# A four-layer decoder on one core: the convolutions of its delta section moved from VectorE to TensorE

## The chip, the cores and the metric

One core of one Trainium2 chip (trn2). The metric is the device time of one execution in microseconds (us). Engines: TensorE (PE in the rows, PEld its weight loads), VectorE (DVE), ScalarE (ACT), GpSimd (POOL), SyncE (SP).

## The reference

A decoder of four layers with a pre-norm in front of every section, over 32 sequences of 128 tokens with 128 features, all float32. Layer 0 is delta attention, cross attention, gated FFN; layer 1 attention, mixer, experts; layer 2 attention, cross attention, experts; layer 3 a Mamba block, cross attention, experts. The change is in the delta section. Cut to what matters (H = 4 heads of 32 features):

```python
q, k, v = (silu(causal_conv4(h @ W, taps)) for ...)      # a filter of 4 taps per channel
beta = sigmoid(h @ Wb)
delta = delta_rule_chunkwise(q / |q|, k / |k|, v, beta)  # the whole recurrence, a triangular inverse by doubling
local = causal_conv(v, local_w)                          # 7 taps per channel
mid = causal_conv(v, mid_w)                              # 25 taps per channel
feats = mean and variance of each of local, mid, delta, v per head, 6 mean products of pairs   # 14 per head
p = softmax(mlp([h, feats])) * 0.96 + 0.01               # four weights per head and token
y = norm(norm(p0*local + p1*mid + p2*delta + p3*v)) @ Wo
x = x + y
```

## The kernel before

Two streams (`stream(u)`, L622) each take 8 groups of G = 2 sequences through all twelve sections, one half round apart. Every engine has one in-order queue. Each section is a tuple of generators, one per engine (`pe_f`, `act_f`, `dve_f`, `pool_f`), that `yield` at their steps. `in_turns` (L2563) walks both streams' generators in an order written out by hand of a planner, the strings `TURNS` and `END_TURNS` (L65): "0" or "1" is the next step of that stream, and "w" (for TensorE) issues one `warm` matmul (L2555, bf16, 128x256, at L2560), whose result nobody reads. The strings before have 1193 "w" for an iteration of the loop and 1308 for the end.

The program has a first stretch (stream 1's delta, cross, FFN and L1 attention, with the loading of weights), a loop of three iterations of two rounds for both streams, an end stretch, and the last experts. There are 16 delta sections: 1 in the first stretch, 4 in each iteration, 3 in the end stretch. PSUM's 8 banks form one ring for both streams (`Psum`, L304): `open` takes the next bank in TensorE's order and waits until it is emptied; `hold=True` keeps a bank out of the ring until it is closed.

The delta section (`delta`, L1869), arrays being 128 channels x 256 columns (2 sequences x 128 tokens) unless said otherwise:

- TensorE projects q, k, v (L1938, one float32 matmul each) and beta; ScalarE copies the three into padded tiles (L2090).
- VectorE makes the filters tap by tap (`tap`, L2192): the first tap of each by a tensor_scalar (L2199), each further one by a scalar_tensor_tensor (L2196). For q, k, v 4 taps; then 7 of `local` and 25 of `mid`, the latter in two partial sums that L2254 adds. That is 38 of L2196 and 6 of L2199. 18 of the `mid` taps stand between the evictions of the score matrices (L2250).
- ScalarE applies SiLU (L2101) and squares (L2105); TensorE sums the squares per head (L1947); GpSimd raises them to -1/2, both in one instruction (L2374); TensorE spreads them (L1956); VectorE scales q and k (L2239).
- TensorE forms the score matrices (L1967), transposes local, mid, v*beta and v to token order (L1976) and inverts the triangular blocks in levels of small matmuls (L1984, 32x32 tiles); ScalarE and VectorE evict. In level 2 VectorE also reduces the products that GpSimd formed from the token-order arrays (L2267, L2270).
- After the recurrence VectorE builds the 14 features (L2292 to L2309: products, reductions, three copies, five small operations), TensorE transposes them and runs the router (L2043 to L2066), and softmax, mixing, norm and output projection follow. VectorE makes a copy (L2320) for ordering alone.

The context of a group (norm, transposes and masks: `ctx_pe` L728, `ctx_act`, `ctx_dve`, `ctx_pool`) is worked after the delta section, ahead of the cross attention (L2482 to L2484).

Of the kernel before, what the change touches and what calls it, by code (L numbers as in the profile page):

```python
# [20 lines left out]
U32 = mybir.dt.uint32  # L21
# [5 lines left out]
G = 2  # L27
STREAMS = 2
# [25 lines left out]
SCRATCH = 9888  # L54

VALUE_ROWS = [DH * (NI * j + i) + e for i in range(NI) for j in range(NJ) for e in range(DH)]
SECTIONS = ["L0_delta", "L0_cross", "L0_ffn", "L1_attn", "L1_mix", "L1_moe", "L2_attn", "L2_cross", "L2_moe",
# [8 lines left out]
    ("1100wwwwwwwwwwwwwwww1ww0101000wwwwwwwwwwwww1wwww111101wwwwwwwwwwwwwwwwwwwwwwwwwwwwwwwwwwww011wwwwwwwwwwwwww"  # L66
     "wwww101110111101wwww1110111111011111110wwww1wwwwwwwww1111www0111111110011000101011011010101001011wwwww1wwww"
     "wwwwwwwwwwwwww0w01010www1000w010www10011011110011111111110101111001www011001wwwwwwwwwwww1wwww10www010001001"
     "w111111w1111w111111w111101w0110ww010wwwwwwwwwwwwwww0www1wwww10111011100wwwww1111111011111111101110111111110"
     "011001001001ww1010111000010101011101111111011w0101w0001111wwwww01011wwwwwww11111101ww00wwwwwww01010101ww010"  # L70
     "001wwwwwww0101100100111011001011w0111011000011101wwwwwwwwwwwwwwwwwww111001www01101wwwwwwwwwwwwwwwww0wwww010"
     "11001010101wwwwwwwwww00110ww01001001101wwwwww01010010100011010101001000111010000010010100001000000000000011"
     "0www0110wwwwwwwww0111101111001111www11001w1001000ww1001000010000w000000wwwwwwwwww010wwwwwwwwwwwwwwwwwwww0ww"
     "ww010110101000000w0010000wwwwwwwwwwwwwww01000www000010011www00wwwwwww1wwwwwwwwwww01w00000010wwwwwww1w000000"
     "0000000101011110011000011100000011000000101001101110011001010000100000011w010111w11www010000010wwwwwwwwwwww"
     "wwwwww000000110w11010wwwwwwwwwwww00010100000wwwwwwwwwwwwwwwwwwwwwwwwwwwwwww10001000010wwwwwwwwwwwwwwwwww011"
     "000wwwwwwwwwwwwwwwwwwwwwwww1000100000wwwwwwwww1www00100ww001000000wwwwwwwwwwwwwwwwww00010ww1www100110011100"
     "001010010wwwww010110w110110wwww01wwwwwww01101wwwwwwwwwwwwwwwwwwwww0ww10011100001001000001010101000wwww110ww"
     "wwwwww10111110111101111101w111111wwwwww10100001www1wwww110wwwwwwwwwwwwwwwwwwwwwwwwwww1wwww111011110wwwwwwww"
     "wwwwwwwwwwwwwwwwwwwwwwww1110111011wwwwww01wwww11110111101111111110111111110ww00011101110010110110111110www1"  # L80
     "1ww10010wwwwwwwwwwwwww0w001000w10100ww0wwwww10ww0111110110111111111010111101100ww1100wwwwwwwwwwww1wwww10www"
     "010001001w111111w1111w111111w1111011001wwww010wwwwwwwwwwwwwww0www1wwww101wwwwww01101101www11111110111111111"
     "011110111100111111000010011111000111101001011010101110111w0101w00011111ww0110wwwwwwwww1111110wwwww010wwwww0"
     "1101001100100100101w01000110111001011100www0101101wwwww011110wwwwwwwwwwwwwwwww10111w0w1101wwwwwwwwwwwwwwwww"
     "wwwww01www001101001010wwwwwwwwwwwwwwwwww010010w1101000110www1wwww001100010010110ww00101000110101000110w0101"
     "001000010000000000001w001w0wwwww1010wwww011111011011111www11010w1100000ww10010000100100w000000wwwwwwwwww00w"
     "wwwwwwwwwwwwwwwwwww0wwww0101101100000100wwwww000000wwwww00100wwwwww0001010010wwwwwww10wwwwwwwwwww0wwww00010"
     "1000wwwwwwwwwww10000ww00000101001111000001010101100000101000001011011100010001100011000000000011www011w101w"
     "11w10100010010wwwwwwww0000000101110wwwwwwwwwwwwwww01ww000010000wwwwwwwwwwwwwwwwwwwwwwwww0000wwwwwwwwwwwwwww"
     "wwwww0010www10w00100wwwwwwwwwww000wwwwwww101wwwwww000wwwwwwwwwwwww101000wwwwwwwwwwwwww10www100010000wwwwwww"  # L90
     "wwwwwwwwwwww10100010001101111w0010001wwww010101www0100010w0111wwwwww0111www0wwwwwwwwwwwwww10www0wwww0101100"
     "001001001000010101000wwww1wwwwwwwwwww01011111011111111111w111111wwwwww1"),
    ("10101100000101000101011101110111100001001000011000101011000010111101001111000010110000110111110011111000100"
     "01001111101101011111111111101111111000011011100001111101111111001010101110111111111101010010011010001101000"
     "11100101010001001010010010100000101010110101010001001000010001011011000001111100000100000001100000001000100"
     "10110101001001000010010010010101010001100010111011110100000100000000010011101001100100111001011010101010101"
     "11101011011011011101100001011101011111011110100000110001100111011101110110100010010101000100100110100001111"
     "10100111101000011100100011111001111100000100101111101100111111111111011111100100111111011100001101111111000"
     "11010111111111011110101001011001010101000100110011010001001010001010000100110001011011001001001000001010100"
     "11100000111011000001000001000100000110100101100000011001000011010001001010001001000101111101110100001000000"  # L100
     "000010110101000101010110100110111010100111101101001111011110100100010111011111011111"),
    ("10101101100100100011100010101001011010000101101001010010110101001010101101100110001111011001111111101111110"
     "01100101111111010111100010101101000110010001000111000010010001011010010110011010111100101001011110001000000"
     "00001111110101111110111101001100111001011101100111011001110110100101110100101110001000110010000100111101011"
     "00000101000010111001100100100100010100000000000110011101100101110011011110111111111100011101011100101111001"
     "10110100000101110100010000010100110101100010001100000100101110010000001001000010011011110111100000011000001"
     "01001010010000100101010110100011011011011111101010011101111001001101010111000010100100100101010100101010001"
     "01110110000110111101100101001101101101110111111111110001101011111110110111000101010110001100100011001010000"
     "01010001011100111001001010111010101001011110000100000000011111101011111110110100110101110011011101001101101"
     "10110110100101101010101110001000110001000001110110110000110001000101110011001001010000101000000001000110011"  # L110
# [102 lines left out]
def host_layout(a):  # L213
# [8 lines left out]
    for n in ("conv_q_w", "conv_k_w", "conv_v_w", "local_w", "mid_w", "r_w1"):  # L222
        w["d_" + n] = a["L0_attn_" + n]
# [2529 lines left out]
```

## Time and profile before

| | |
|---|---|
| median of 3 runs | 4099.56 us (4097.8 to 4100.81) |
| the profiled execution's own time | 4101.76 us |
| its span, first to last instruction | 4099.9 us |
| mean granted TensorE clock over the span (1 is 2.4 GHz) | 0.951 |
| first stretch / loop iteration (3) / end stretch / last experts, by the trace | 150 / 980 / 925 / 86 us |

A busy time is the union of a group's intervals. A float32 matmul leaves two records (x2) and two weight loads. Matmuls are pipelined: the start of one to the start of the next is what it costs TensorE; its own duration is longer.

### The profile page before, as it was taken

To read this page: it belongs to the slowest core of one execution; us is meant where nothing else is said; L and a number is where in the kernel's file an instruction comes from. 1 tells how busy PE (TensorE), PEld (TensorE's weight loads), DVE (VectorE), ACT (ScalarE), POOL (GpSimd) and SP (SyncE) were. 2 spreads that over 40 slices of the span, in tenths; PEclk is the share of its full clock that TensorE was granted. 3 is DMA by queue.
4 is the path that set the end of the run, shared out by engine and by line. 5 is a ranking of instruction groups with operands and counts; after the bars stand their busy time and mean duration, and the time that the engine had idled before them with its cause. 6 is when DMAs were issued, how large, how long until landed. Compare 5 with 4: busy or idle time off the path is not lost. (4 is left out here: it accounts for less than half of the span.)

```text
span 4099.9 us, 100990 instructions
## 1 busy us (share of the span) xinstructions
PE 3809.7 (93%) x41447; PEld 2740.3 (67%) x41447; DVE 3002.7 (73%) x7740; ACT 1911.3 (47%) x4424; POOL 640.6 (16%) x924
## 2 busy tenths in 40 slices
PE   4899989999999989999989998999999999999987
PEld 3576666676666676676767666676766667666765
DVE  5668777686877868778776877868787687876762
ACT  2355444545336453464435644355543645335441
POOL 2110212111120121202111020210212012120003
PEclk6899989999999989999899998999999999999998
DMA  3300000000000000000000000000000000000012
GB/s 96 80 2 1 10 1 10 1 5 6 5 7 1 9 2 9 2 2 9 2 10 2 1 10 1 10 2 1 10 1 10 1 9 2 7 2 1 4 37 69
DMA packets 52824, 46.00 MB, mean 11 GB/s; under 512 B 8354, under 2 KB 48914, under 8 KB 52126
## 3 DMA queue, kind: packets, MB, share of 16 engines
q1 hardware_dynamic: 48076, 32.94, 3.0%
q8 instruction: 336, 5.51, 0.5%
q0 software_dynamic: 2560, 5.79, 0.4%
q14 instruction: 138, 1.13, 0.1%
q10 hardware_dynamic: 1714, 0.63, 0.1%
HBM read 27.25 MB, written 12.62 MB: 10 GB/s over the span
## 5 line engine op out<-in xcount | busy, mean ns | idle before, releaser
L2560 PE MATMUL banks<-ident_bf 128*128 128x256 bf16 x4887 | 699.3, 284 | 56.0 <-issue 21.7
L2560 PEld LDWEIGHTS banks<-ident_bf 128*128 128x128 bf16 x4887 | 486.5, 103 | 196.1 <-issue 58.4
L1014 DVE TENSOR_REDUCE scratch<-banks 128x4 f32<-128x512 f32 x512 | 324.0, 684 | 91.0 <-PE banks L838 37.8
L865 PE MATMUL banks<-scratch 32*128 32x512 f32 x2048 | 346.2, 655 | 8.5 <-DVE scratch L1849 5.1
L980 ACT ACTIVATE scratch<-banks 128x512 f32<-128x512 f32 x512 | 269.0, 601 | 154.6 <-PE banks L835 73.3
L1698 PE MATMUL banks<-scratch,w_ident 128*128 128x256 f32 x1024 | 283.4, 401 | 56.2 <-DVE scratch L1849 55.3
L423 ACT ACT_TABLE_LOAD x254 | 325.9, 1283 | 12.0 <-PE banks L1190 7.4
L1843 DVE TENSOR_TENSOR_SCAN scratch<-scratch 128x512 f32<-128x512 f32 x256 | 314.3, 1228 | 10.8 <-ACT scratch L1786 5.9
L1786 ACT ACTIVATE scratch<-scratch,ssm_A 128x256 f32<-128x256 f32 x512 | 229.2, 501 | 183.6 <-DVE scratch L1843 171.8
L686 POOL TENSOR_TENSOR 0_rstd<-0_var,minus_half 128x2 f32<-128x2 f32 x96 | 77.8, 810 | 1177.3 <-DVE 0_var L704 954.9
L1363 ACT ACTIVATE scratch<-banks,w_e_b 128x256 f32<-128x256 f32 x448 | 193.6, 475 | 143.6 <-PE banks L1319 142.5
L1698 PEld LDWEIGHTS banks<-scratch,w_ident 128*128 128x128 f32 x1024 | 182.8, 196 | 99.8 <-DVE scratch L1849 71.8
L1984 PEld LDWEIGHTS banks<-scratch 32*32 32x32 f32 x10496 | 198.5, 115 | 70.1 <-issue 50.7
L1327 PE MATMUL banks<-experts,scratch 128*128 128x128 f32 x1792 | 241.0, 279 | 1.0 <-issue 0.9
L1327 PEld LDWEIGHTS banks<-experts,scratch 128*128 128x128 f32 x1792 | 228.6, 192 | 19.9 <-issue 8.2
L1984 PE MATMUL banks<-scratch 32*32 32x32 f32 x10496 | 226.0, 202 | 11.6 <-issue 10.1
L686 POOL TENSOR_TENSOR 1_rstd<-1_var,minus_half 128x2 f32<-128x2 f32 x96 | 74.0, 771 | 967.8 <-DVE 1_var L704 697.3
L1022 DVE RECIPROCAL scratch<-banks 128x128 f32<-128x128 f32 x128 | 122.3, 955 | 136.7 <-PE banks L920 135.4
L920 PE MATMUL banks<-scratch 128*32 128x128 f32 x4096 | 213.5, 280 | 4.0 <-issue 1.6
L920 PE MATMUL banks<-scratch,w_slots 128*32 128x128 f32 x4096 | 205.9, 273 | 0.0
L1713 PE MATMUL banks<-scratch,sel_state_bf 96*128 96x256 bf16 x1024 | 185.1, 282 | 6.9 <-DVE scratch L1837 4.3
L1837 DVE TENSOR_TENSOR scratch<-scratch,banks 128x512 f32<-128x512 f32 x256 | 174.4, 681 | 18.3 <-PE banks L1713 16.1
(513 smaller groups left out, 7708.7 us busy)
## 6 DMA issues: line engine op xcount, KB each, us to landing
expert_in<-scratch SPq DMA_DIRECT2D x1, 4112.0 KB, 27.1
experts<-in_e_W SPq DMA_DIRECT2D x14, 256.0 KB, 5.6
scratch<-expert_in SPq DMA_DIRECT2D x2, 1542.0 KB, 12.2
w_e_W<-in_e_W SPq DMA_DIRECT2D x3, 704.0 KB
experts<-in_e_w SPq DMA_DIRECT2D x1, 1792.0 KB, 7.9
experts<-in_e_w SPq DMA_DIRECT2D x2, 896.0 KB, 11.9
scratch<-expert_in SPq DMA_DIRECT2D x2, 514.0 KB, 4.2
1_xres<-in_x SPq DMA_DIRECT2D x8, 128.0 KB, 2.5
```

What stands on the lines that cost most here:

```text
L423: act.preload_act_table_set(name)
L865: last = pe.matmul(row_tiles(t), lhs[r, col(s)], rhs[r, s], start=True, stop=letter == "S" and mask is None, skip_group_check=True)
L920: last = pe.matmul(t[32 * i:32 * i + 32, k * L:(k + 1) * L], W["slots"][:, 32 * j:32 * j + 32] if k else vslot[:, s, j, i, :], pT[:, s % 2 ...
L980: P.give(act.activation(pT[:, s % 2, j, :], t, ACT.Exp), f"{nm}.T{s}{j}")
L1014: P.give(dve.tensor_reduce(negm[:, s, NI * j:NI * j + NI], row_tiles(t), X, ALU.max, negate=True), f"{nm}.S{s}{j}")
L1327: last = pe.matmul(t[:, col(s)], hid[:, e % RING, c, col(s)], w2[:, 2 * e + c, :], start=c == 0, stop=c == 1, skip_group_check=True)
L1363: P.give(act.activation(hid[:, e % RING, c, :], t, ACT.Gelu, bias=W["e2_b1"][:, 2 * e + c:2 * e + c + 1]), f"{nm}.u{e}.{c}")
L1698: last = pe.matmul(total[:, c * N:(c + 1) * N], ident[:], yc[:, k % RING, j, :], start=False, stop=n == DS - 2 and j == 1, skip_group_chec ...
L1786: ins = act.activation(decay[:, k % RING, j, :], dstart[:, c, :], ACT.Exp, scale=ssm_A[:, c, n + j:n + j + 1])
L1843: dve.tensor_tensor_scan(*flat, 0.0, ALU.mult, ALU.add).then_inc(ev(nm + ".state"), 1)
L1984: last = pe.matmul(t[dst, h * width:(h + 1) * width], lhs(h), rhs(h), start=True, stop=True, skip_group_check=True)
L2560: pe.matmul(banks[:, bank, 0:N].rearrange("p (s f) -> p s f", s=G), ident_bf[:], spread(ident_bf[:], G), start=True, stop=True, skip_group ...
```

## The change

The taps of the q, k, v filters are multiplied into the projection weights once, at the start (`tap_weights_dve`), and each projection becomes four accumulating matmuls over a shifted, padded hT. The 7- and 25-tap filters become diagonal products on TensorE: 32 taps, four 32-channel groups r and four column groups c, in 8 rounds of 16 float32 matmuls of 32x32 weights by 256 columns; the partial sums of a group r go into a bank of its own, four ScalarE copies of 128x512 take them out, four more matmuls sum over c (`both`), and one more copy follows. Feature sums are reduced straight into `feat`; their scale is folded into the router's weight. The inverse lengths come in two steps. The reductions of level 2 are moved behind the levels. The context work is done in steps (`side`) inside the delta section. hT gets 3 columns of padding. The turn strings are new: 979 "w" per iteration instead of 1193, and 926 in the end stretch instead of 1308.

```diff
+        def tap_weights_dve(dve):
+            dve.wait_ge(s_folded, 16 * len(folded_loads))
+            for n in ("k", "q", "v"):
+                taps = W[f"d_taps_{n}"].rearrange("p (k f) -> p k f", k=CONV_K)
+                dve.tensor_tensor(tap_W[n][:], spread(W[f"d_W{n}"], CONV_K), taps, ALU.mult).then_inc(s_taps, 1)
+        def tap_diagonals_dve(dve):
+            for diag, name, taps in ((mid_diag, "d_mid_w", MID_K), (local_diag, "d_local_w", LOCAL_K)):
+                dve.tensor_tensor(diag[:], spread(W["blocks"][:, 5, :], taps), spread(W[name][:], 32, 2), ...
...
+                            def project(n):
+                                t = P.open(pe, f"{nm}.{n}")
+                                for tp in range(CONV_K):
+                                    last = pe.matmul(row_tiles(t), tap_W[n][:, tp, :], hT_pad[:, :, tp:tp + L], ...
...
+                            share_of = [[("mid", n) for n in range(c, MID_K, 4)] + [("local", n) for n in range(3 - c, LOCAL_K, 4)]
+                                        for c in range(4)]
+                            rounds = len(share_of[0])
+                            def taps(i):
+                                for c in range(4):
...
+                                    for r in range(4):
+                                        bank = P.bank(f"{nm}.cv{r}")
+                                        ins = pe.matmul(row_tiles(bank[quads[c], at * N:(at + 1) * N]), diag[quads[r], n, :],
+                                                        vpad[quads[r], :, o:o + L], start=i == kinds.index(kind), ...
...
+                            P.wait_given(pe, nm + ".v")
+                            for r in range(4):
+                                P.open(pe, f"{nm}.cv{r}", hold=True, width=2 * N)
+                            for i in range(rounds):
+                                if i and i % 2 == 0:
+                                    yield
+                                if i == rounds // 2:
+                                    wide(1)
+                                    yield
+                                taps(i)
...
+                            t = P.open(pe, nm + ".both", width=2 * N)
+                            for r in range(4):
+                                last = pe.matmul(t[quads[r], :], W["blocks"][:, 5, :], parts[:, r, :], start=True, stop=True, ...
...
+                                if lv == 1:
+                                    yield
+                                    yield from tokens()
+                                if lv < 4:
+                                    yield
+                                    next(side, None)
...
+                            for r in range(4):
+                                yield
+                                t = P.take(act, f"{nm}.cv{r}")
+                                P.give(act.copy(parts[:, r, :], t), f"{nm}.cv{r}")
...
-                            for tp in range(CONV_K):
-                                yield
-                                for k in (2, 1, 0):
-                                    tap(k, conv[:, k, :, :], pads[:, k, :, tp:tp + L], W[names[k]], tp,
-                                        f"{u}.conv" if tp == CONV_K - 1 else None)
...
-                            for n in range(LOCAL_K):
-                                o = PAD - LOCAL_K + 1 + n
...
-                                tap("local", local, vpad[:, :, o:o + L], W["d_local_w"], n)
-                                mid_taps(n, n + 1)
...
-                            dve.tensor_tensor(mid, mid, mid_odd, ALU.add).then_inc(ev(nm + ".mid"), 1)
...
-                            dve.tensor_copy(psums[:, :, 2, :], cross_sums[:, :, 2, :])
-                            dve.tensor_copy(psums[:, :, 5:8:2, :], cross_sums[:, :, 0:2, :])
-                            q.link(dve.tensor_copy(psums[:, :, 9, :], cross_sums[:, :, 3, :]))
-                            mean = feat[:, :, 0:8:2, :]
-                            q.link(dve.tensor_scalar(mean, sums, 1.0 / DELTA_D, None, ALU.mult))
-                            q.link(dve.tensor_tensor(tmp, mean, sums, ALU.mult))
-                            q.link(dve.tensor_tensor(tmp, psums[:, :, 0:4, :], tmp, ALU.subtract))
-                            dve.tensor_scalar(feat[:, :, 1:8:2, :], tmp, 1.0 / (DELTA_D - 1), None, ALU.mult)
-                            dve.tensor_scalar(feat[:, :, 8:14, :], psums[:, :, 4:10, :], 1.0 / DELTA_D, None,
-                                              ALU.mult).then_inc(ev(nm + ".feat"), 1)
+                            q.mark(dve.scalar_tensor_tensor(out=tmp, in0=feat[:, :, 10:14, :], scalar=-1.0 / DELTA_D, ...
+                            for s in range(G):
+                                ins = dve.tensor_reduce(feat[:, s, 0:4], cross[:, s], X, ALU.add)
+                            q.link(ins)
+                            dve.tensor_tensor(feat[:, :, 3:7, :], feat[:, :, 3:7, :], tmp, ALU.add).then_inc(ev(nm + ".feat"), 1)
```

## Rows read from the trace of the kernel before

**Rows 1.** The page, section 1: busy us, share of the span, instructions.

```profile
PE 3809.7 (93%) x41447; PEld 2740.3 (67%) x41447; DVE 3002.7 (73%) x7740; ACT 1911.3 (47%) x4424; POOL 640.6 (16%) x924
```

**Rows 2.** Busy time by stretch: first, one loop iteration, end.

```profile
core 0: us, PE busy (x) PEld busy (x) DVE busy (x) ACT busy (x) POOL busy (x), PEclk, DMA share, GB/s
0.00:150.00 150.00, 84.50 (x1214) 60.13 (x1214) 74.98 (x208) 44.56 (x115) 28.59 (x50) 0.69 0.47 118
150.00:1130.00 980.00, 931.82 (x10251) 668.72 (x10251) 744.76 (x1927) 473.63 (x1100) 152.10 (x220) 0.96 0.02 5
...
3089.00:4014.00 925.00, 871.77 (x9140) 632.18 (x9140) 678.47 (x1734) 431.44 (x985) 122.66 (x180) 0.97 0.03 7
```

**Rows 3.** The warm matmuls alone (L2560): page group, and a run in the timeline.

```profile
L2560 PE MATMUL banks<-ident_bf 128*128 128x256 bf16 x4887 | 699.3, 284 | 56.0 <-issue 21.7
1146.98 4.09 PE L2560 MATMUL banks<-ident_bf 128*128 128x256 bf16 x36
```

**Rows 4.** Busy time in tens of us around one delta section of stream 1.

```profile
950.00:960.00 10.00, 9.48 (x61) 6.57 (x60) 9.69 (x30) 5.31 (x13) 2.81 (x6) 1.00 0.00 0
...
1010.00:1020.00 10.00, 8.29 (x41) 5.53 (x40) 1.22 (x1) 9.86 (x15) 0.00 (x0) 0.66 0.01 2
1020.00:1030.00 10.00, 4.61 (x22) 3.26 (x22) 8.44 (x18) 2.54 (x7) 2.95 (x2) 0.62 0.00 0
```

**Rows 5.** TensorE's waits: waited for, us in total, times, longest.

```profile
PE banks L1698 <- DVE scratch L1849: 55.3, 21, 8.4
```

**Rows 6.** Timeline of VectorE, filter taps: start, us, engine, line, operation.

```profile
931.63 0.35 DVE L2199 TENSOR_SCALAR scratch<-scratch,w_d_conv_v_w 128x256 f32<-128x256 f32 x1
931.89 0.35 DVE L2199 TENSOR_SCALAR scratch<-scratch,w_d_conv_k_w 128x256 f32<-128x256 f32 x1
...
932.81 0.48 DVE L2196 SCALAR_TENSOR_TENSOR scratch<-scratch,w_d_conv_k_w 128x256 f32<-128x256 f32 x1
933.21 0.48 DVE L2196 SCALAR_TENSOR_TENSOR scratch<-scratch,w_d_conv_q_w 128x256 f32<-128x256 f32 x1
```

**Rows 7.** Timeline of VectorE, the feature arithmetic: its first and last instruction.

```profile
1004.35 0.17 DVE L2301 COPY scratch<-scratch 128x8 f32<-128x8 f32 x1
...
1005.47 0.18 DVE L2309 TENSOR_SCALAR scratch<-scratch 128x48 f32<-128x48 f32 x1
```

**Rows 8.** Timeline of TensorE: float32 matmuls, untiled, in row tiles, in 32x32 tiles.

```profile
183.45 1.03 PE L1190 MATMUL banks<-1_hT,w_e_W 128*128 128x256 f32 x4
...
201.15 1.13 PE L1190 MATMUL banks<-1_hT,w_e_W 128*128 128x256 f32 x4
...
202.77 0.75 PE L1984 MATMUL banks<-scratch 32*32 32x32 f32 x64
203.45 0.70 PE L1190 MATMUL banks<-1_hT,w_e_W 128*128 128x256 f32 x2
...
212.38 0.59 PE L851 MATMUL banks<-1_hT,w_a_Wq_swap 128*128 128x256 f32 x2
212.81 0.59 PE L851 MATMUL banks<-1_hT,w_a_Wk 128*128 128x256 f32 x2
...
216.50 1.14 PE L865 MATMUL banks<-scratch 32*128 32x512 f32 x8
217.58 1.04 PE L835 MATMUL banks<-causal_bf,ident_bf 128*128 128x512 bf16 x4
```

**Rows 9.** Groups of ScalarE and GpSimd: busy us, mean ns of one, idle before.

```profile
L2123 ACT COPY scratch<-banks 128x512 f32<-128x512 f32 x32 | 18.3, 588 | 6.7 <-PE banks L1976 6.0
L2090 ACT COPY scratch<-banks 128x256 f32<-128x256 f32 x48 | 17.7, 373 | 31.8 <-PE banks L1938 28.4 <-POOL scratch L2365 2.8
L2374 POOL TENSOR_TENSOR scratch<-scratch,minus_half 128x16 f32<-128x16 f32 x16 | 47.4, 2964 | 44.6 <-DVE scratch L2218 44.6
L2415 POOL TENSOR_TENSOR scratch<-scratch,minus_half 128x8 f32<-128x8 f32 x16 | 32.1, 2008 | 81.0 <-DVE scratch L2348 81.0
```

**Rows 10.** The first stretch: TensorE busy, clock, DMA share, GB/s.

```profile
10.00:20.00 10.00, 4.10 (x10) 0.95 1.01 221
```

More of the change, by code:

```diff
@@ L93 @@
[L93 to L101, printed above, removed]
@@ L1919, in delta, with beside @@
                         last_place = early[-1]
[L1920 to L1921 removed]
+                        feat = last_place.take(G * NFEAT).rearrange("p (s k h) -> p s k h", s=G, k=14)
+                        assert last_place.at <= CTX_PLACE
+                        def beside(engine, *args):
+                            return iter(()) if part == "first" else context[engine](*args)
                         AT, NT = (lambda s, h, m=m: mats[:, s, h, m, :] for m in range(2))
@@ new lines, in pe_f @@
+                            for k, n in enumerate(("k", "q", "v")):
+                                yield
+                                if part == "first":
+                                    pe.wait_ge(s_taps, k + 1)
+                                project(n)
+                                if n != "k":
+                                    yield
+                                    if part == "first":
+                                        pe.wait_ge(s_weights, 16 * len(early_loads))
+                                    length(2 - k)
+                                if n == "q":
+                                    yield
+                                    t = P.open(pe, nm + ".beta")
+                                    P.close(pe.matmul(row_tiles(t), W["d_Wb_wide"][:], hT, start=True, stop=True), nm + ".beta")
@@ L2213, in dve_f @@
-                            yield
-                            dve.wait_ge(ev(nm + ".silu"), 1 + before(nm + ".silu"))
-                            def lengths():
-                                t = P.take(dve, nm + ".len")
-                                P.give(dve.tensor_scalar(inverse.rearrange("p k s h -> p (k s h)"), t[:, 0:2 * G * DELTA_H],
-                                                         EPS_UNIT, None, ALU.add), nm + ".len")
-                            def mid_taps(first, last):
-                                for n in range(first, last):
-                                    tap("odd" if n % 2 else "even", mid_odd if n % 2 else mid, vpad[:, :, n:n + L],
-                                        W["d_mid_w"], n)
@@ L2481, in steps @@
                                 args[0].wait_ge(s_setup, 2)
-                                if part != "first":
-                                    yield from context[engine](*args)
-                                    yield
                             work = sections[name][engine](*args)
```

516 lines of the change are left out of this document (279 added, 237 removed).

## The prediction

> **What bounds the kernel now.** I read the engines' shares first. TensorE is busy 3809.7 us, VectorE 3002.7, ScalarE 1911.3 [rows 1]: TensorE looks like the bound. The group of warm matmuls takes that back: 4887 of them are busy 699.3 us, 0.143 us each [rows 3]. So TensorE's own work is 3110 us, 76% of the span, and VectorE's is 73%. Two engines are about equally loaded, and neither is full.
>
> The stretches say how the rest is made up [rows 2]. An iteration has 980 us, TensorE busy 932, so 48 us idle, and three iterations agree within 2.5 us of busy time; the end stretch has 53 us idle. Together that is about 200 us idle in 3864. The granted clock is 0.96 (0.97 in the end): of its two levels, 1.2 and 2.4 GHz, the low one holds 6 to 8% of the time, and half of that time is lost, some 145 us. So, between 150 and 4014 us, TensorE's queue is an identity: time = own work + warm matmuls + idle (200) + what the low clock costs (145). Every cost of the change has to enter one of these four.
>
> The tens of us round one delta section show where neither engine is full [rows 4]. While the taps run (950 to 960) VectorE is busy 9.69 of 10 us. At 1010 to 1030, where this section's router and softmax run beside the start of the other stream's Mamba block, TensorE is idle 7 us and the clock is at 0.62 to 0.66, though VectorE in one of the two windows does 1.22 us: a chain of small steps over the engines decides there. The longest of TensorE's waits, 55.3 us, is for VectorE in the Mamba block [rows 5], which the change does not touch; a tap of the other stream can only have been queued ahead of it.
>
> **What VectorE loses.** A scalar_tensor_tensor starts 0.40 us after the one before, a tensor_scalar 0.26 [rows 6]. Per section 38 x 0.40 + 6 x 0.26 + 0.3 for the sum at L2254 = 17.1 us. The feature arithmetic goes from 1004.35 to 1005.65, 1.3 us [rows 7], to two operations of 0.2; two further small ones (L2320, L2345) go at 0.2 each. The reductions stay about as long, since they read as many elements. That is 18.4 us per section, 294 us over 16, 10% of VectorE's time. It is bounded by 240 (small operations bring nothing, taps overlap more) and 310.
>
> **What TensorE gains.** A float32 matmul of 256 columns starts 0.43 us after its like [rows 8]. Per section:
> - Projections: 12 instead of 3, 9 x 0.43 = 3.9 us.
> - Taps: 8 rounds of 16 matmuls. No row has 16 tiles of 256 columns. Four row tiles of 512 columns are done in 1.08 us, where four untiled ones would need 3.4 [rows 8]: row groups run beside each other. 32 matmuls of 32x32 by 32 columns (64 records) take 0.68 us, 0.021 each [rows 8], so 16 can be issued in 0.34, less than the 0.43 that the columns need. Lower end 8 x 0.43 = 3.4 us; upper end, if only four run together, 32 x 0.43 = 13.8. I take the lower end, since it is the 32x32 row that is nearest in form, with 0.1 us for each of four pieces, the difference between 1.13 and 1.03 us of the same untiled matmuls behind a tiled and an untiled one [rows 8]: 3.8 us. Nothing excludes more; less than 3.4 is excluded by the columns.
> - `both`: four tiles of 512 columns, as L865, 1.1 us, and 0.1 for the change of form.
>
> Together 8.9 us, 142 over 16 sections; with the upper end 308.
>
> The page "TensorE: Matmul & The Clock Gate" of the Trainium skill (Part 3, Measured speedup vs the span model) reports 10.6 times for 16 tiles of 512 columns, and a span of one matmul plus 4 ns per further tile. By that a round would be one matmul long, and the sum above would stand.
>
> **What the warm matmuls give back.** 3 x 214 + 382 = 1024 fewer. At 0.143 each -146 us; at the pace of a long run, 4.09 us for 36 or 0.114 [rows 3], -116. I take 0.143, the mean over short runs too. Own work and warm matmuls then come to 142 - 146 = -4 us: the order of TensorE's queue is as long as before.
>
> **ScalarE, GpSimd, queues.** ScalarE gets five copies of 128x512 and loses three of 128x256: 5 x 0.59 - 3 x 0.37 = +1.8 us per section [rows 9], 29 us in all, hidden since it is busy 47%; if its cover goes, what is late are the four held banks and `both`. Behind `both` wait the token transposes, but they now stand behind level 1, so the score matrices and the first level cover the copies. GpSimd's inverse lengths are two instructions of 8 columns at 2.0 us instead of one of 16 at 2.96 [rows 9], +1.0 us, and the first result 1.0 us earlier; behind them in its queue stands the product for v, which is needed only by the tokens. VectorE no longer waits for GpSimd's products in level 2; level 3 moves up and the reductions wait where the router does not yet need them. The context work moves into the levels' waits: all its instructions stay, and the cross attention starts without it. These parts I cost at nothing here; they are in the idle time, next.
>
> **Idle and clock.** Pool: 200 + 145 = 345 us. With VectorE's load down by a tenth, and the load of TensorE as before, I take a tenth of it as going: -35 us. Bounds: -130, if each section's chain shortens by all that VectorE loses less what TensorE gains (16 x (17.1 - 8.9)); and +70, if half of the clock's 145 comes on top, because 1024 fillers are missing.
>
> **First stretch.** DMA runs at 221 GB/s and full share [rows 10]; 0.79 MB of broadcast taps more is 3.6 us, and VectorE builds the tap tables, about 3.5 us. Against that, some 9 of the 17 us of taps stood on that lone section's path. Taken as 0, between -8 and +8.
>
> **Sum.** Against the span 4099.9 us: -4 - 35 + 0 = 4061. The profiled execution took 4101.8 and the median is 4099.6, so span and median can be set equal. Forecast 4060 us. A difference of 0.2%, 8 us, is about what a measurement can tell.
>
> **Rivals.**
> - *The section's chain was the bound* (for it: idle and low clock at 1010 to 1030 and VectorE full at 950 to 960; against it: the other stream's work is on TensorE at the same time, 9.5 of 10 us). All of 130 us comes: 4100 - 4 - 130 = 3966. Chance 0.17.
> - *Nothing is given back.* TensorE's order is as long as before, and the idle time is that of Mamba and the norms: 4096, within 8 us. Chance 0.13.
> - *Slower by the fillers.* The dense 32x32 rounds and fewer warm matmuls leave the clock low more often. Price: half of 145 us, so 4100 - 4 + 70 - 35 = 4131, and with no idle gained 4166; it decides from 39 us on. For it: the low clock stands at the small matmuls' end, where few fillers are. Against it: the taps are 128 more matmuls of 256 columns. Chance 0.19.
> - *Slower by the tiles.* If a 32x32 tile shares its column group's time with the other row groups, the upper end holds and 16 x 10.4 = 166 us are added, all in TensorE's order: 4061 + 166 = 4227; it decides once the eight rounds of a section take 2.2 us more than their columns need (35 us over 16 sections). Row tiles alone run together; both forms at once no row shows. Chance 0.06.
> - *Slower by the banks.* The four held banks leave four for both streams until ScalarE has made four copies of 0.59 us. That is 2.4 us behind the taps; if the other stream's next `open` meets each, 16 x 2.4 = 38 us, of which the gain of 35 pays most: 4099; with copies late by one table load of 1.28 us as well, 4120. Chance 0.07. The page "TensorEngine Tiling (Array Packing)" of the Trainium skill (PSUM Bottleneck) warns of just this: tiling speeds up the matmuls and not the emptying of PSUM. By it the time would be the 4120 of this rival.
> - The rest, 0.38, is the forecast's own case, 4020 to 4092.
>
> Faster: 0.38 + 0.17 = 0.55. Same: 0.13. Slower: 0.19 + 0.06 + 0.07 = 0.32. The range 3965 to 4150 leaves out the tiles and a part of the fillers' case and of the chain's.
>
> **What would show it.** Right: VectorE busy near 2710 us; own work of TensorE near 3250 by the groups; a tap round starting every 0.43 to 0.5 us; idle plus low clock between 150 us and the end near 310. Wrong: a tap round over 1 us; a mean clock below 0.95; waits of TensorE for the copies of the four banks; or idle time under 150 us, which would give the larger gain.

## The result, and the profile after

The changed kernel takes 4127.65 us (median of 14 runs, 4100.45 to 4138.43), the kernel before in the same set 4098.37 (14 runs). The ratio is 1.0064, 95% interval 1.0045 to 1.0083: 26 us slower. The forecast was 4060 us, faster with a chance of 0.55; the time lies inside the range, the direction was wrong. All differences below are such ratios times 4098 us, each against the kernel before on the same chip. The 95% interval of one is 4 to 16 us to either side, as its ratio shows; a difference between two runs has the intervals of both. The five sets of experiments ran on five chips and did not repeat the changed kernel, so wherever a run is set beside it, the two meet only through their ratios.

The profiled execution of the changed kernel was its fastest, 4100.45 us. The runs of this kernel follow the granted clock: 0.962 in this one, 0.951 in the slowest, 0.9545 in their median. The kernel before has medians of 0.954 and 0.955 in the sets of experiments, so between the medians the clock does not differ. What is read below from this trace shows less than the median's loss.

The page, section 1, of the changed kernel, for [rows 1]:

```profile
PE 3795.2 (93%) x44935; PEld 2728.1 (67%) x44935; DVE 2723.7 (66%) x6850; ACT 2012.8 (49%) x4512; POOL 621.9 (15%) x926
```

VectorE lost 279 us (294 forecast). ScalarE gained 101 where 29 were forecast. Busy time by stretch, for [rows 2]: first, three iterations, end.

```profile
0.00:152.00 152.00, 97.62 (x1493) 67.58 (x1496) 58.10 (x157) 46.06 (x117) 25.00 (x52) 0.74 0.47 122
152.00:1140.00 988.00, 928.85 (x11175) 667.39 (x11168) 675.82 (x1703) 504.71 (x1126) 147.36 (x220) 0.97 0.02 5
1140.00:2135.00 995.00, 933.64 (x11159) 670.11 (x11159) 674.88 (x1700) 504.76 (x1126) 147.26 (x220) 0.97 0.02 5
...
3128.00:4013.00 885.00, 844.02 (x9604) 611.44 (x9601) 623.26 (x1565) 438.43 (x993) 121.95 (x180) 0.98 0.03 7
```

These are the rows to start from. An iteration is 8 to 15 us longer than the 980 of before, with 59 to 64 us of TensorE idle instead of 48 to 51, though VectorE has 70 us less to do in it. The end stretch is 40 us shorter. A loss in the loop and a gain at the end cancel in this execution.

The groups of the warm matmuls, of the wait of [rows 5], and of ScalarE's table loads in the changed kernel:

```profile
L2626 PE MATMUL banks<-ident_bf 128*128 128x256 bf16 x3863 | 557.5, 284 | 96.0 <-DVE scratch L1856 22.6 <-DVE scratch L1882 18.3 <-issue 17.6
PE banks L1731 <- DVE scratch L1882: 31.9, 20, 5.0
L428 ACT ACT_TABLE_LOAD x310 | 397.7, 1283 | 21.2 <-PE banks L1222 13.1 <-POOL scratch L2423 2.7
```

The fillers' wait for the same VectorE line in the kernel before:

```profile
PE banks L2560 <- DVE scratch L1849: 2.0, 8, 0.3
```

Warm matmuls fell by 142 us (forecast 146), so TensorE's own work is 3795.2 - 557.5 = 3237.7, 127 more than before (forecast 142). The wait of TensorE's own matmuls for VectorE in the Mamba block fell from 55.3 to 31.9 us, but most of this moved to the fillers, which wait for the same line (L1882, before L1849) 18.3 us instead of 2.0. A filler waits until its bank is emptied, and holds up what stands behind it: the idle time ahead of the fillers rose from 56.0 us in [rows 3] to 96.0. Table loads rose from 254 to 310, 72 us of ScalarE's time: the new order of ScalarE's turns changes function sets more often, which I had not counted.

The tap rounds in TensorE's timeline of the changed kernel (start, us, records; two records are one float32 matmul, so x64 is two rounds of 16):

```profile
1156.57 1.97 PE L1975 MATMUL banks<-0_hT,tap_Wv 128*128 128x256 f32 x8
1158.38 0.59 PE L1222 MATMUL banks<-1_hT,w_e_Ws 128*128 128x256 f32 x2
...
1159.79 1.50 PE L2008 MATMUL banks<-scratch,mid_diag 32*32 32x256 f32 x64
1161.21 1.13 PE L1222 MATMUL banks<-1_hT,w_e_Ws 128*128 128x256 f32 x4
```

Two rounds take 1161.21 - 1159.79 = 1.42 us, 0.71 a round, between the forecast's ends of 0.43 and 1.73 and above the 0.5 named as its upper mark. That is 1.9 us a section, 30 in all, more than I had for the taps. By source line, TensorE's busy time over the whole program (the number behind the window and its length) is, first for the projections of the kernel before (L1938), then for the projections (L1975), the taps (L2008) and `both` (L2060) of the changed one:

```profile
0.00:4100.00 4100.00, 37.29 (x128) 24.19 (x128) 0.95 0.04 11
```

```profile
0.00:4099.00 4099.00, 93.18 (x384) 71.65 (x384) 0.96 0.04 11
0.00:4099.00 4099.00, 95.03 (x4096) 57.30 (x4096) 0.96 0.04 11
0.00:4099.00 4099.00, 17.62 (x128) 2.56 (x128) 0.96 0.04 11
```

So the added pieces are busy 93.2 - 37.3 + 95.0 + 17.6 = 168 us, more than the 142 forecast. That the own work as a whole rose by only 127 is due to other groups: the products of L865 (now L897), for one, which the change does not touch, are busy 326.1 us instead of 346.2, for a reason that no run shows. The 127 itself is one trace's: the one-table runs below, at clocks of 0.956 and 0.953, differ by 147 us of own work, the two without fillers by 110.

### The profile page after: what moved, and what is told of

It reads as the page before. It is cut to its first block and busy times, and to the rows that moved or that the text cites. A ratio compares the mean times of both kernels' runs of the same rounds, so it can differ in the third digit from the quotient of the medians.

```text
span 4098.7 us, 107198 instructions
## 1 busy us (share of the span) xinstructions
PE 3795.2 (93%) x44935; PEld 2728.1 (67%) x44935; DVE 2723.7 (66%) x6850; ACT 2012.8 (49%) x4512; POOL 621.9 (15%) x926
## 5 line engine op out<-in xcount | busy, mean ns | idle before, releaser
L2626 PE MATMUL banks<-ident_bf 128*128 128x256 bf16 x3863 | 557.5, 284 | 96.0 <-DVE scratch L1856 22.6
L2626 PEld LDWEIGHTS banks<-ident_bf 128*128 128x128 bf16 x3863 | 377.3, 102 | 203.7 <-issue 44.8
L428 ACT ACT_TABLE_LOAD x310 | 397.7, 1283 | 21.2 <-PE banks L1222 13.1
L897 PE MATMUL banks<-scratch 32*128 32x512 f32 x2048 | 326.1, 651 | 3.5 <-DVE scratch L1046 1.4
L1731 PE MATMUL banks<-scratch,w_ident 128*128 128x256 f32 x1024 | 274.7, 392 | 33.4 <-DVE scratch L1882 31.9
L1882 DVE TENSOR_TENSOR scratch<-scratch,banks 128x512 f32<-128x512 f32 x256 | 175.4, 685 | 10.6 <-PE banks L1746 3.7
```

The source lines that it names most:

```text
L428: act.preload_act_table_set(name)
L897: last = pe.matmul(row_tiles(t), lhs[r, col(s)], rhs[r, s], start=True, stop=letter == "S" and mask is None, skip_group_check=True)
L1731: last = pe.matmul(total[:, c * N:(c + 1) * N], ident[:], yc[:, k % RING, j, :], start=False, stop=n == DS - 2 and j == 1, skip_group_chec ...
L2626: pe.matmul(banks[:, bank, 0:N].rearrange("p (s f) -> p s f", s=G), ident_bf[:], spread(ident_bf[:], G), start=True, stop=True, skip_group ...
```

## The experiments

Four kinds of theory stood against each other. "Length": TensorE's own work is the path, and fillers traded for it are not an even trade. "Clock": fewer fillers cost clock. "Tables": ScalarE's loads. "Order": the new turns.

**No warm matmuls in either kernel.**

```
-            for u in turns:
+            for u in turns.replace("w", ""):
```

> The old kernel with all 4887 warm matmuls left out. Length: it stays ahead of the changed one without fillers by 20 to 60 us. Clock: it falls back more than the changed kernel does (it has lost 1024 fillers more), and comes within 10 us of it or behind it.

> The changed kernel with all 3863 warm matmuls left out, the order of the other steps as it is. Theory 'length' (TensorE's own work of the change, +127 us in the trace, replaced the fillers one for one, so that nothing was left to gain): the order of TensorE gets 557 us shorter on paper, yet the time stays within 3% of 4128, since the fillers stand where it would wait, and the gap to the old kernel without fillers is as large or larger than now (+29 us). Theory 'clock' (the lower number of fillers lets the clock fall more often): mean clock falls by 0.05 or more, time rises by over 60 us, and the gap to the old kernel without fillers closes or turns, because then neither has any.

The kernel before: 4194.28 us, ratio 1.0228 (1.0211 to 1.0245). The changed one: 4260.51, ratio 1.0396 (1.0376 to 1.0416). The clock falls to 0.874 and 0.873. Pages of the two, before first:

```profile
PE 3550.4 (85%) x36560; PEld 2462.3 (59%) x36560; DVE 2999.4 (72%) x7740; ACT 1914.7 (46%) x4424; POOL 639.1 (15%) x924
```

```profile
PE 3660.6 (86%) x41072; PEld 2556.7 (60%) x41072; DVE 2725.3 (64%) x6850; ACT 2011.5 (47%) x4512; POOL 622.0 (15%) x926
```

With no fillers at all and the same clock, the change costs 1.68%, 69 us, more than with them. So their missing is not what slows it.

**One table set for all functions.** Silu, Gelu and Ln become Tanh, so almost no table is loaded.

```
-EXP, SILU, GELU, LN = "exp_and_others", "silu_and_others", "gelu_and_others", "natural_log"
+EXP = SILU = GELU = LN = "exp_and_others"
```

> The old kernel with the same replacement (254 table loads, 326 us of ScalarE). Tables: gains, but 25 us or more less than the changed one. Length: gains as much as the changed one within 15 us.

> The changed kernel with SiLU, GELU and Ln replaced by Tanh, which is in one table set with Exp: no table loads but the first per stretch (310 before, 398 us of ScalarE), other functions are computed. Theory 'tables' (the new order of turns switches tables 18 times more in each iteration, 23 us of ScalarE, and that is what the loop lost): it gains clearly more than the old kernel does by the same edit, 25 us or more beyond it, and the gap of +29 us goes to zero or below. Length: both gain about alike, and the gap stays at +15 us or more.

Before: 4077.22 us, ratio 0.9943 (0.9927 to 0.996), 23 us gained by 249 loads fewer. Changed: 4121.63, ratio 1.0071 (1.0054 to 1.0089), nothing gained by 305 fewer. The gap grew to 52 us, where "tables" wanted it gone: "tables" falls.

**Half of the taps; and their order.**

```
                             def taps(i):
+                                if i in (2, 3, 4, 5):
+                                    return
```

> Leaves out rounds 2 to 5 of the 8 rounds in which TensorE multiplies the diagonal tap matrices (256 of 512 small matmuls of a delta section), so q, k and v miss those taps; VectorE's and ScalarE's work, the warm matmuls and the order are the changed kernel's. A round took 0.71 us in its trace, so a section is 2.84 us shorter on TensorE, 45 us over 16 sections. 'Length' (TensorE's own work took the place of the fillers and is the path): 4128 - 45 = 4083, ratio to the kernel before 0.996, and the granted clock moves little. 'Order' (the new turns make TensorE wait for VectorE and ScalarE, and its work sits beside those waits): under 12 us off, 4116 or more, ratio over 1.003, and the waits for VectorE and ScalarE grow by most of the 45. 'Clock' (less activity, lower clock): slower than the changed kernel.

4091.48 us, ratio 0.9988 (0.997 to 1.0005), 31 us less than the changed kernel, for 45 us of TensorE (an estimate, 4 rounds of 0.71 us in 16 sections). The expectation counted wrongly: a section has 128 small matmuls, 256 records, of which half are left out; the time of 2.84 us a section stands. "Length" holds and "order" as it was put there falls: about 0.7 us came back per us removed, 0.5 to 0.9 by the intervals. ScalarE's wait for the taps went from the first row (changed kernel) to the second (this run):

```profile
ACT scratch L2220 <- PE banks L2008: 51.7, 16, 8.2
```

```profile
ACT scratch L2222 <- PE banks L2010: 12.8, 12, 1.8
```

```
-for c in range(4): ...
-    for r in range(4):
+for r in range(4):
+    for c in range(4): ...
```

> The same 64 small matmuls per call of the taps, issued with the row of the weight tile as the outer loop and the column as the inner one, so that four matmuls that follow each other write four different column groups. If the 0.71 us of a round comes from four matmuls of one column group after another, the round falls toward the 0.43 us that one untiled matmul of this size took in the kernel before: 8 x 0.28 x 16 = 36 us less on TensorE and, by 'length', a time of about 4092. If the 64 instructions themselves (issue, weight loads) set the 0.71, nothing changes: 4128 within 8 us.

A miss: 4146.3 us, ratio 1.0111 (1.0089 to 1.0132), slower by 19 us than the changed kernel. A pair of rounds still takes 1.43 us in its timeline:

```profile
1170.56 1.50 PE L2008 MATMUL banks<-scratch,mid_diag 32*32 32x256 f32 x64
1171.99 1.13 PE L1222 MATMUL banks<-1_hT,w_e_Ws 128*128 128x256 f32 x4
```

So the order of rows and columns does not set the 0.71. Its clock was 0.949; why it lost 19 us stays open.

**Fewer and more warm matmuls.** A counter drops 21 or 42 of 100, or doubles 26.5 of 100.

```
+                    if u == "w":
+                        k += 1
+                        if int(k * 0.21) > int((k - 1) * 0.21):
+                            continue
```

> The kernel before with 21 in 100 of its warm matmuls taken out evenly, 4887 to about 3860, which is the changed kernel's count; nothing else differs. 'Length' with a plan already at its bound: fillers lie in idle time, their loss costs only clock. Without any filler the kernel before lost 96 us, so a share of 21 in 100 costs 0 to 20 us: 4100 to 4118. If more than half of the changed kernel's loss of 30 us comes back here, fewer fillers and not new work carry it ('clock'); under 5 us says the fillers' number is not it.

> The changed kernel with 26.5 in 100 more warm matmuls, each new one right behind an old one: about 4885, the kernel before's count, 146 us more of filler time. 'Clock': the fillers it lost are what it misses, so it comes to within 10 us of the kernel before, 4100 to 4110, with a granted clock over 0.965. 'Length': TensorE has no room for them beside its own new work, so they push the path: 4160 to 4270, slower than the changed kernel though the clock rises.

> The changed kernel with 21 in 100 of its warm matmuls taken out evenly, 3863 to about 3050. The same cut made the kernel before 0.33% faster (about 14 us), and 26.5 in 100 more made the changed kernel 37 us slower. 'Length': a filler costs about a quarter to a third of its 0.143 us here too and the clock holds: 812 fillers give 20 to 30 us, 4098 to 4108. 'Clock': at fewer fillers the granted clock falls below 0.94 and the time is 4128 or more.

> 42 in 100 of the warm matmuls of the kernel before out, to about 2835. With none it took 4194, with 79 in 100 of them 4081. Length carried on gives 4070, balance 4080 to 4110. By 'length' the gap between this and the changed kernel at 58 in 100 is the same 45 us as between the two at 3860 fillers (4081 against 4128), since TensorE's own work is then what differs; if the gap closes to under 20, the fillers' places in the new order made the loss.

> 42 in 100 of the changed kernel's warm matmuls out, to about 2240. Without any the time was 4261 at a clock of 0.873, so somewhere the loss of clock outruns the gain of length. 'Length' carried on from the first cut would give 4075 to 4085; a balance of the two gives 4100 to 4135 and a clock near 0.93. Over 4140 says the first fillers taken were the last free ones.

| kernel | fillers | us | ratio | clock in its trace |
|---|---|---|---|---|
| before, thin | 3863 | 4081.43 | 0.9967 (0.9953 to 0.998) | 0.951 |
| before, thin42 | 2835 | 4090.93 | 0.9987 (0.9972 to 1.0002) | 0.940 |
| changed, thick | 4885 | 4164.13 | 1.0155 (1.0131 to 1.0178) | 0.954 |
| changed, thin | 3054 | 4119.77 | 1.0053 (1.0031 to 1.0075) | 0.948 |
| changed, thin42 | 2242 | 4155.8 | 1.0168 (1.0128 to 1.0209) | 0.935 |

With the kernel before's count of fillers the changed kernel is 37 us slower than with its own, and not level with the kernel before: "clock" falls. And with the changed kernel's count the kernel before gets 14 us faster, where 0 to 20 us of loss were expected. The changed kernel gained only 5 us from the same cut, inside the noise, where "length" had 20 to 30 and "clock" a loss; with 42 in 100 taken out it lost 43. The group shows what 1024 fewer fillers take off in it, from the 699.3 of [rows 3]:

```profile
L2560 PE MATMUL banks<-ident_bf 128*128 128x256 bf16 x3863 | 577.5, 285 | 53.4 <-issue 19.4 <-DVE scratch L1823 10.2 <-PEq L2633 5.7
```

122 us less of filler time, 14 us of gain: in the kernel before, these fillers lie mostly in time that was idle anyway. In the changed kernel 122 us more (557.5 to 678.9) cost 37. Among the counts tried, the kernel before is fastest at 3863, the changed one at 3863 and 3054, which the noise does not tell apart.

**VectorE's work alone.** 21 of the 25 middle taps left out in the kernel before.

```
                                 for n in range(first, last):
+                                    if 2 <= n < MID_K - 2:
+                                        continue
```

> The kernel before without 21 of the 25 VectorE taps of the middle convolution in each delta section (336 instructions of 505 ns by their row, about 150 to 170 us of VectorE's busy time, over half of the 294 that the change takes off); TensorE's instructions and fillers and the order are the kernel before's, and one path of the delta section misses those taps. My forecast's step gave 35 us for 294 of VectorE, so 18 to 20 here: 4080, ratio 0.9955. 'Chain bound' (VectorE's waits carry the time): 60 or more off, 4040. 'Nothing given back' (the order written out keeps the time with TensorE): within 6 us of 4100.

4064.24 us, ratio 0.9926 (0.9909 to 0.9944): 30 us for 130 us of VectorE (3002.7 to 2872.7 by the page):

```profile
PE 3786.9 (93%) x41447; PEld 2730.1 (67%) x41447; DVE 2872.7 (71%) x7404; ACT 1908.2 (47%) x4424; POOL 630.2 (16%) x924
```

That is 0.23 us per us, twice the 35 for 294 of my forecast, and more than the 18 to 20 us expected of this run. This step was too small, on the side that speaks for the change.

**TensorE's work alone, and the whole shift in the old order.** `full` issues so many float32 matmuls of the identity to the bank opened next; `swap` takes this, the feature arithmetic in place, fewer taps on VectorE, and the thin fillers. Two of the three places of `full`:

```
                                 yield
+                                if name != "beta":
+                                    full(pe, 3)
                                 t = P.open(pe, f"{nm}.{name}")
...
                                     pair = (hh, hh + 1)
+                                    full(pe, 2)
```

> The kernel before with 19 more float32 128x256 matmuls of the identity in each delta section (9 with the projections, 8 with the mask products, 2 with the transposes to tokens), written to the bank that is opened next and used by nothing: 19 x 0.43 = 8.2 us a section, 131 over 16, about the 127 that the change added to TensorE's own work; all warm matmuls stay. By the price from the run without half of the taps (33 us for 45) it loses 96: 4193. If TensorE's work is a path in the old order as fully as in a chain of its own it loses 131: 4228. If the old order has 200 us of idle time to lay it into, as my forecast's net of -4 had it, under 30: 4125.

> The change's shift of work laid into the old order: the added matmuls of the run with load, the feature arithmetic in place, 32 of VectorE's 44 taps per section left out (all but the first and last of each convolution, so those paths miss them), and the warm matmuls cut by 21 in 100 to the changed kernel's count. By the prices so far: +96 for TensorE, -65 to -70 for about 270 us of VectorE, -16 for the fillers: about 4108. 'Length' alone explains the changed kernel if this comes to 4120 or more; if it is 4112 or less, what is left up to 4128 belongs to the new order and to ScalarE's added work; under 4090 says that the order is the main cause.

Load: 4213.02 us, ratio 1.0277 (1.0244 to 1.0309), +114 us. Swap: 4174.03, ratio 1.0187 (1.015 to 1.0223), +77 us. Pages of the two:

```profile
PE 3946.4 (93%) x42055; PEld 2854.7 (68%) x42055; DVE 3004.4 (71%) x7740; ACT 1911.8 (45%) x4424; POOL 638.2 (15%) x924
```

```profile
PE 3853.1 (92%) x41031; PEld 2766.3 (66%) x41031; DVE 2789.7 (67%) x7101; ACT 1909.9 (46%) x4424; POOL 629.1 (15%) x924
```

137 us more on TensorE cost 114, 0.83 per us, in a queue that has 200 us of idle time. Swap was expected at 4108 and came 66 above it. If the fillers' 14 us hold beside the load, 213 us less of VectorE give back 114 - 14 - 77 = 23 us here, not 50; with three intervals in it, the 23 is uncertain by some 20. The prices do not simply add. And this shift of work in the old order costs three times what the change costs, which pointed to a gain in the new order.

**Feature sums alone.**

```
-dve.tensor_copy(psums[:, :, 2, :], cross_sums[:, :, 2, :])
...
+q.mark(dve.tensor_reduce(feat[:, s, 4:10, :], prod[s], X, ALU.add))
...
+dve.tensor_tensor(feat[:, :, 4:6, :], feat[:, :, 4:6, :], tmp[:, :, 0:2, :], ALU.add)
```

> The kernel before with one part of the change alone: sums, products and cross terms of the features are reduced straight into the feature tile, the scale sits in the router's weights, three copies and five steps of arithmetic fall to a scaled square and three additions. It touches VectorE alone, about 2.5 us a section, 40 in all: by VectorE's price of 0.25 a gain of 10 us, 4087; as much as 25 if the section's own chain is what TensorE waits for here; nothing if the order written out hides it.

> The same with 21 in 100 of the warm matmuls taken out evenly. The two gains add if they come from different places: 4081 - 10 = 4071, ratio 0.994. If the fillers only moved aside for VectorE's delays, the second gain shrinks to under 5 us: 4080.

4096.37 us, ratio 1.0001 (0.9988 to 1.0015); and 4083.77, ratio 0.9966 (0.9951 to 0.9982), no better than thin fillers alone. VectorE lost only 14 us by the page (3002.7 to 2988.7), not 40. This part of the change is worth nothing that these runs can measure.

**Where the order gains.** Both kernels with the loop's order in the end stretch.

```
-turns = [""] * 5 if first else END_TURNS if last else TURNS
+turns = [""] * 5 if first else TURNS
```

> The changed kernel with the loop's order of turns in its end stretch too (every engine); nothing else differs. Stream 1 then ends with 196 steps of stream 0 still to come, against 15. If the end order carries the gain, the end stretch grows from 887 us to 925 to 960 and the time to 4165 to 4200, a ratio of 1.016 to 1.024; the loop iterations stay at 995. If the end stretch was shorter for what the change takes off each section, under 10 us are lost: 4138.

> The same in the kernel before: 207 steps of stream 0 alone instead of 195, and 300 warm matmuls with them instead of 364. By 'end order' its own end order brought nothing over the loop's: 4100 within 12 us. If it loses as much as the changed kernel does, the loop's order is simply bad in this stretch and the comparison says nothing of the 15 against the 195 steps.

Changed: 4168.75 us, ratio 1.0186 (1.015 to 1.0221). Before: 4094.59, ratio 0.9993 (0.9984 to 1.0003). The end order is worth 50 us in the changed kernel, with some 16 us of uncertainty, and nothing in the kernel before. Two rows of TensorE's timeline bracket the end stretch, its first fillers (idle before them until PEq) and the first transpose of expert rows behind it. Kernel before, changed kernel, changed kernel with the loop's order in the end:

```profile
3089.93 3.59 PE L2560 MATMUL banks<-ident_bf 128*128 128x256 bf16 x16 [4.96 <-PEq L2623]
4023.55 1.12 PE L2654 MATMUL banks<-w_ident,scratch 128*128 128x128 f32 x4 [12.39 <-DMA scratch<-expert_in]
```

```profile
3127.67 2.74 PE L2626 MATMUL banks<-ident_bf 128*128 128x256 bf16 x12 [4.39 <-PEq L2689]
4022.83 1.12 PE L2720 MATMUL banks<-w_ident,scratch 128*128 128x128 f32 x4 [12.66 <-DMA scratch<-expert_in]
```

```profile
3150.45 3.27 PE L2626 MATMUL banks<-ident_bf 128*128 128x256 bf16 x16 [4.03 <-PEq L2689]
4084.24 1.12 PE L2720 MATMUL banks<-w_ident,scratch 128*128 128x128 f32 x4 [10.58 <-DMA scratch<-expert_in]
```

The stretches are 933.6, 895.2 and 933.8 us, so the traces show 39 of the 50. In the first and the third, stream 1 is done while stream 0 has 195 and 196 of its TensorE steps to go; in the second 15. The short tail is not shown to be the cause: the run replaced the order of every engine, and with it came 16 more table loads (326) and 53 more fillers (3916). The loop is where the loss sits. From the start of its second iteration to the end stretch (two iterations) the kernel before takes 3089.93 - 1134.91 = 1955 us, the changed one 3127.67 - 1144.91 = 1983, swap 1998, by these rows (before, changed, swap three times); the last one closes swap's end stretch, which is 946.8 us:

```profile
1134.91 3.60 PE L2560 MATMUL banks<-ident_bf 128*128 128x256 bf16 x16 [9.16 <-issue]
```

```profile
1144.91 3.60 PE L2626 MATMUL banks<-ident_bf 128*128 128x256 bf16 x16 [8.45 <-issue]
```

```profile
1150.85 2.96 PE L2582 MATMUL banks<-ident_bf 128*128 128x256 bf16 x13 [8.22 <-issue]
3149.24 1.03 PE L2582 MATMUL banks<-ident_bf 128*128 128x256 bf16 x4 [3.86 <-PEq L2655]
4096.05 1.12 PE L2686 MATMUL banks<-w_ident,scratch 128*128 128x128 f32 x4 [12.49 <-DMA scratch<-expert_in]
```

## Why the prediction was wrong

The sum as it now reads: the shift of work alone +77 (swap), the end order -50 (the two runs above), together +27, against 26 measured. This is one agreement and not two: the changed kernel without its end order lies at +76, beside swap's +77, each with an interval of 14 to 15 us. Swap differs from it in three things: 66 us more of VectorE's work than the changed kernel, none of ScalarE's 101 us, and the old order in the loop with 8.6 us of plain matmuls a section in place of the change's own. They may cancel; no run separates them. That TensorE's own work costs time and the fillers' room does not pay for it is shown; how the loop's loss divides between that, ScalarE and the loop's new order stays open.

- **VectorE loses**: right (279 of 294), though the feature arithmetic is the small part of it.
- **TensorE gains**: near in sum (110 to 147 by the pairs of runs, 142 forecast), wrong for the taps. The step "less than the 0.43 that the columns need" gave 0.43 a round, and a round takes 0.71.
- **What the warm matmuls give back**: the step that failed. It read "own work and warm matmuls then come to 142 - 146 = -4 us: the order of TensorE's queue is as long as before". As busy time this is true, and as time on the path false: 1024 fillers are worth 14 us, 137 us of own work 114. Most of the fillers' time is time in which the queue would have waited; others wait for a matmul of the section. With the rates measured in the kernel before, the step is about 127 x 0.83 - 14 = +91 us, and with the 0.69 of the taps +74.
- **Idle and clock**: 35 us was too low a share for VectorE taken alone (0.23 per us would give 64). Beside the new load on TensorE swap gives 23 for 213, which would be 30 here, near the 35 but not clear of noise. In the profiled execution, the fastest of its kernel, the idle time between 150 us and the end stretch's end did not fall: 3863 - 3636.7 = 226 us, against 202 before. The clock did not bear out the bound of +70 for missing fillers.
- **The rival "slower by the fillers"** gave 4131, near the median, by luck, and is not what happened: adding the fillers made it slower, and the median clock stayed (0.9545, against 0.954 and 0.955).
- **The rival "slower by the tiles"**: the 0.71 of a round lies between its ends and adds 30 us to TensorE's busy time, of the 166.
- **The rival "slower by the banks"**: TensorE waited for a copy of the held banks once, 0.7 us, in the trace after. In the second iteration the fillers' waits of over 1 us for Mamba's VectorE lines start at 1325 and 2031 us at the earliest, more than 80 us behind any taps. So the trace does not bear out the warning that the rival cites from "TensorEngine Tiling (Array Packing)" of the Trainium skill (PSUM Bottleneck).
- **Not foreseen**: the end order, 50 us. The strings of turns are in both kernels, and the count of steps behind stream 1's last would have shown 195 against 15, a reason to look. I had treated the new turns as neutral. Nor had I counted table loads; taking them out brought the changed kernel nothing.
- **ScalarE hidden**: right in effect, as far as table loads can stand for the copies: 391 us less of ScalarE (2012.8 to 1621.7) brought the changed kernel nothing. In the kernel before 320 us less brought 23.

Of the versions tried that still compute the decoder, the kernel before with 21 in 100 of its warm matmuls taken out beats both kernels: 4081.43 us, ratio 0.9967 (0.9953 to 0.998).

## What to carry to other kernels

When work moves between engines, price each part by what waits for it, not by busy time: here a us of TensorE's own work was worth about 0.7 to 0.8, of VectorE's 0.1 to 0.23, of fillers 0.1 when they left the kernel before and 0.3 when they were added to the changed one. A filler that leaves makes little room for work that comes. Where a change brings a new hand-written order, treat the order as a part of its own, its tail too, and time the shift of work in the old order; here the new end order hid a good part of a bad trade.

## What the runs showed that I had not expected

- A round of 16 float32 matmuls on 32x32 tiles with 256 columns takes 0.71 us, where one untiled matmul takes 0.43, whichever of row or column is the outer loop. The page "TensorE: Matmul & The Clock Gate" of the Trainium skill (Part 3, Measured speedup vs the span model), cited ahead, would have it one matmul long plus about 4 ns for each further tile, by an estimate 0.43 + 15 x 0.004 = 0.49; the trace disagrees with 0.71. The page's own figure is for 512 columns and names no type. The granted clock is 1.00 from 1160 to 1162 us here and at the untiled rows of [rows 8], so the low clock is not the reason. In [rows 8] tiles of the same size with 32 columns go out 64 records in 0.68 us, so issue alone does not set the 0.71 either. What does stays open.
- The clock fell little when fillers were cut: 0.951 to 0.940 in the traces for 42 in 100 in the kernel before, and 0.874 with none.
- The changed kernel's runs spread over 38 us, the kernel before's over 19. In its own trace and those of three versions of it (one table, rows first, thin) the end stretch is 895.2 to 898.9 us by the rows used above, while the two iterations ahead of it take 1983 to 2023; so between these versions the difference sits in the loop. The changed kernel itself has one trace, so that its own spread sits there too is likely and not shown.
- 249 table loads of 1283 ns fewer brought the kernel before 23 us, 305 fewer brought the changed one nothing, though ScalarE is busy under half of the time in both. Why they differ stays open.
